# All-pairs dot products: TensorE's loop turned so that it begins with products and ends with transposes

## What was changed

The order within a turn becomes products of unit k-2, then transposes of unit k, for the four units of the turn. The Ifs and the three small products are gone, the loop has 16 turns, and two units of products lie behind it. In front, units -2 and -1 are multiplied from zeros that VectorE writes into both slots of xt_sb (in four memsets); their results are overwritten. The slots of x_sb are numbered by the unit, and the counts that other engines wait for are shifted to match. The two blocks left out here only remove the tile zeros and an empty line.

```diff
     TURNS = GROUPS // BG
     PBODY = XS
-    S0 = XS - 1
+    AHEAD = 2
     PTURNS = UNITS // PBODY
-    WARM, N = 3, 512
-    assert GU % XS == GU % XTS == PBODY % XS == PBODY % XTS == PARTS * PBODY % GS == GP % GS == 0
+    N = 512
+    assert AHEAD == XTS and GU % XS == GU % XTS == PBODY % XS == PBODY % XTS == PARTS * PBODY % GS == GP % GS == 0
     assert UNITS == PTURNS * PBODY and GROUPS == TURNS * BG
     N0 = sum(F - 1 - i for i in range(HF))
...
         def products(k):
             return gram_ps[:, k % GS, 0:J * MP].rearrange("p (j m) -> p j m", m=MP)
+        def of_part(k, part):
+            return xt_sb[:, k % XTS, :].rearrange("d (q s c) -> d s q c", q=Q, s=PARTS)[:, part, :, :]
         def store(eng, done, n, begin, end):
             eng.dma_start(out_groups[n, :, begin:end], rows[:, n % RS, begin:end]).then_inc(done, 16)
...
                 for k in range(GU):
                     if n * GU + k >= XS:
                         sp.wait_ge(transposed, 2 * STEPS * (n * GU + k - XS + 1))
-                    sp.dma_start(x_sb[:, (k + S0) % XS, :], x_units[n, k]).then_inc(loaded[(k + S0) % XS], 16)
+                    sp.dma_start(x_sb[:, k % XS, :], x_units[n, k]).then_inc(loaded[k % XS], 16)
             for n in range(len(STORE_AT), GROUPS - 1):
                 sp.wait_ge(packed, (n + 1) * NP)
                 store(sp, stored[n % RS], n, 0, NOUT)
...
         @block.tensor
         def _(pe):
             def transpose_unit(turn, k):
-                slot = (k + S0) % XS
-                pe.wait_ge(loaded[slot], 16 * (turn + (k >= 0)))
+                pe.wait_ge(loaded[k % XS], 16 * (turn * (PBODY // XS) + k // XS + 1))
                 for n in range(STEPS):
-                    pe.wait_ge(moved, 2 * (STEPS * (turn * PBODY + S0 + k) + n) + 2)
+                    pe.wait_ge(moved, 2 * (STEPS * (turn * PBODY + k + AHEAD - 1) + n) + 2)
                     pe.sem_inc(begun, 1)
                     for t in range(TB):
                         c = (n * TB + t) * D
                         for half in range(2):
                             p0 = half * HP
-                            last = nc.tensor.transpose(xt_ps[:, n, half, t, :], x_sb[p0:p0 + HP, slot, c:c + D],
+                            last = nc.tensor.transpose(xt_ps[:, n, half, t, :], x_sb[p0:p0 + HP, k % XS, c:c + D],
                                                        ident[p0:p0 + HP, p0:p0 + HP])
                             if t == TB - 1:
                                 last.then_inc(transposed, 1)
             def gram_unit(turn, k):
-                pe.wait_ge(moved, 2 * STEPS * (turn * PBODY + S0 + k + 2))
+                pe.wait_ge(moved, 2 * STEPS * (turn * PBODY + k + 1 + AHEAD))
                 for part in range(PARTS):
                     n = k * PARTS + part
-                    pe.wait_ge(evicted, (turn * PBODY + S0 + 1) * PARTS + n + 1)
+                    if k < 0:
+                        pe.wait_ge(zeroed, n + PARTS * AHEAD + 1)
+                    pe.wait_ge(evicted, (turn * PBODY + AHEAD) * PARTS + n + 1)
                     for m in range(MP):
                         for j0, i0 in ((0, 0), (F, HF)):
                             for q in range(Q):
...
                                                         xt_sb[:, k % XTS, c + i0:c + F], start=True, stop=True)
                     last.then_inc(grams, 1)
-            pe.wait_ge(zeroed, 1)
-            for n in range(WARM):
-                nc.tensor.matmul(gram_ps[:, 0, 0:BLK], zeros[:, :], zeros[:, 0:BLK], start=True, stop=True)
-            with pe.Fori(0, PTURNS + 1) as turn:
-                with pe.If(turn > 0):
-                    for k in range(-S0, 0):
-                        transpose_unit(turn, k)
-                        gram_unit(turn, k - 1)
-                with pe.If(turn < PTURNS):
-                    pe.wait_ge(ident_ready, 1)
-                    transpose_unit(turn, 0)
-                    pe.wait_ge(zeroed, 2)
-                    gram_unit(turn, -1)
-            gram_unit(PTURNS, -1)
+            with pe.Fori(0, PTURNS) as turn:
+                for k in range(PBODY):
+                    gram_unit(turn, k - AHEAD)
+                    if k == 0:
+                        pe.wait_ge(ident_ready, 1)
+                    transpose_unit(turn, k)
+            for k in range(PBODY - AHEAD, PBODY):
+                gram_unit(PTURNS - 1, k)
         @block.scalar
         def _(act):
-            act.sem_inc(moved, 2 * STEPS * (S0 + 1))
+            act.sem_inc(moved, 2 * STEPS * AHEAD)
             for u in range(UNITS):
                 dst = xt_sb[:, u % XTS, :].rearrange("d (q h c n t) -> d n h q c t", q=Q, h=2, n=STEPS, t=TB)
                 for n in range(STEPS):
                     for half in range(2):
                         act.wait_ge(transposed, 2 * (STEPS * u + n) + half + 1)
-                        if n == half == 0 and u >= XTS - 1:
-                            act.wait_ge(grams, PARTS * (u - XTS + 2))
+                        if n == half == 0 and u >= XTS - AHEAD:
+                            act.wait_ge(grams, PARTS * (u - XTS + 1 + AHEAD))
                         src = xt_ps[:, n, half, :, :].rearrange("d t (c q) -> d q c t", q=Q)
                         nc.scalar.copy(dst[:, n, half, :, :, :], src).then_inc(moved, 1)
                 if u % GU == GU - 1 and u // GU in STORE_AT:
...
         @block.vector
         def _(dve):
-            nc.vector.memset(zeros[:, :], 0.0).then_inc(zeroed, 1)
-            nc.vector.memset(xt_sb[:, XTS - 1, :], 0.0).then_inc(zeroed, 1)
-            dve.sem_inc(evicted, GS + PARTS * (S0 + 1))
+            for k in range(AHEAD):
+                for part in range(PARTS):
+                    nc.vector.memset(of_part(k, part), 0.0).then_inc(zeroed, 1)
+            dve.sem_inc(evicted, GS + PARTS * AHEAD)
             nc.vector.memset(square[:, :, J * HF:SQ], 0.0).then_inc(padded, 1)
             def evict_group(turn, g):
                 for k in range(GP):
-                    dve.wait_ge(grams, (turn * BG + g) * GP + PARTS + k + 1)
+                    dve.wait_ge(grams, (turn * BG + g) * GP + PARTS * AHEAD + k + 1)
                     if k == 0 and not (known(turn) and turn == 0):
                         dve.wait_ge(swapped, turn * BG + g - 1)
                     nc.vector.tensor_copy(gram_sb[:, g, :, k * MP:(k + 1) * MP], products(k)).then_inc(evicted, 1)
-                dve.wait_ge(evicted, GS + PARTS * (S0 + 1) + (turn * BG + g + 1) * GP)
+                dve.wait_ge(evicted, GS + PARTS * AHEAD + (turn * BG + g + 1) * GP)
                 if not (known(turn) and turn == 0):
                     dve.wait_ge(packed, (turn * BG + g - QS + 1) * NP)
```

More of the change, by code:

```diff
@@ L99, in build @@
         ident = sb("ident", [P, P])
-        zeros = sb("zeros", [P, P])
         xt_ps = ctx.enter_context(nc.psum_tensor("xt_ps", [P, STEPS, 2, TB, HP], fp32))
```

## The program it belongs to

```python
NUM_FEATURES = 64
_IU, _JU = np.triu_indices(NUM_FEATURES, k=1)
gram = jnp.einsum('bfd,bgd->bfg', x, x)
return gram[:, _IU, _JU]
```

## The kernel as it stood

| | us |
|---|---|
| median of 3 runs (lowest, highest) | 233.47 (231.58, 233.93) |
| the profiled execution, its own time | 234.98 |
| its span in the trace | 233.1 |
| TensorE products, line 230 | 111.5 busy |
| TensorE transposes, line 216 | 80.7 busy |
| ScalarE copies, line 262 | 131.7 busy |
| VectorE evictions, line 291 | 69.4 busy |
| GpSimd packing, line 155 | 120.7 busy |
| TensorE, all | 187.4 busy (80%) |

### Its profile

The page is one execution under the profiler, slowest core; times in us unless marked ns, Lnnn a source line. Parts: engine busy times, 40 slices in busy tenths (PEclk is TensorE's granted clock), DMA queues, the critical chain, the costliest instruction groups (busy, mean ns, idle before and its releaser), DMA issues. The chain is left out here.

```text
span 233.1 us, 22580 instructions
## 1 busy us (share of the span) xinstructions
PE 187.4 (80%) x10374; PEld 177.6 (76%) x10374; DVE 126.6 (54%) x155; ACT 136.5 (59%) x271; POOL 121.4 (52%) x515
## 2 busy tenths in 40 slices
PE   2682859989898989898999999989988787959500
PEld 2582758989898989898989898989888786959400
DVE  3010218493848484847575757566656646391760
ACT  2333335766776767676767676777766565744350
POOL 1000000939392939393939393949484764819250
PEclk9999779999999999999999999999999999997965
DMA  6978166999999999999999999999999999999961
GB/s 236 423 271 335 30 228 225 388 318 398 387 398 373 332 421 426 419 364 417 426 384 329 418 426 427 375 422 416 409 429 425 422 403 410 382 360 421 421 253 47
DMA packets 11970, 83.85 MB, mean 360 GB/s; under 512 B 1328, under 2 KB 1712, under 8 KB 3760
## 3 DMA queue, kind: packets, MB, share of 16 engines
q1 hardware_dynamic: 10512, 74.13, 80.7%
q10 hardware_dynamic: 1440, 9.50, 10.0%
HBM read 67.11 MB, written 16.52 MB: 359 GB/s over the span
## 5 line engine op out<-in xcount | busy, mean ns | idle before, releaser
L262 ACT COPY xt_sb<-xt_ps 128x512 f32<-128x512 f32 x256 | 131.7, 600 | 83.2 <-PE xt_ps L216 83.0
L155 POOL COPY rows<-square 128x78 f32<-128x78 f32 (+32 forms) x509 | 120.7, 294 | 103.1 <-DVE square L297 102.4
L291 DVE COPY gram_sb<-gram_ps 128x384 f32<-128x384 f32 x128 | 69.4, 551 | 95.6 <-PE gram_ps L230 91.5
L230 PE MATMUL gram_ps<-xt_sb 128*32 128x64 f32 (+1 forms) x8320 | 111.5, 212 | 8.3 <-issue 8.0
L230 PEld LDWEIGHTS gram_ps<-xt_sb 128*32 128x32 f32 x8320 | 103.6, 114 | 13.4 <-issue 8.6
L216 PE MATMUL xt_ps<-ident,x_sb 64*128 64x64 f32 x2048 | 80.7, 230 | 22.1 <-DMA x_sb<-x 10.5
L216 PEld LDWEIGHTS xt_ps<-ident,x_sb 64*128 64x128 f32 x2048 | 72.6, 143 | 26.7 <-issue 25.4
L297 DVE STREAM_TRANSPOSE square<-gram_sb 128x3072 f32<-128x3072 f32 (+2 forms) x17 | 54.1, 3188 | 1.7
L155 ACT COPY rows<-square 128x32 f32<-128x32 f32 (+13 forms) x14 | 3.5, 258 | 4.2 <-issue 3.8
L237 PE MATMUL gram_ps<-zeros 128*128 128x32 f32 x6 | 1.5, 404 | 1.1 <-DVE zeros L281 1.1
L155 DVE COPY rows<-square 128x126 f32<-128x126 f32 (+6 forms) x7 | 2.2, 310 | 0.3
## 6 DMA issues: line engine op xcount, KB each, us to landing
x_sb<-x SPq DMA_DIRECT2D x64, 1024.0 KB, 8.6
out<-rows ACTq DMA_DIRECT2D x9, 1008.0 KB, 9.4
out<-rows SPq DMA_DIRECT2D x6, 1008.0 KB, 18.7
out<-rows SPq DMA_DIRECT2D x1, 370.5 KB, 2.7
out<-rows SPq DMA_DIRECT2D x1, 248.0 KB, 3.1
out<-rows ACTq DMA_DIRECT2D x1, 207.0 KB, 2.8
out<-rows SPq DMA_DIRECT2D x1, 182.5 KB, 6.8
```

The lines of the kernel that those rows point to most:

```text
L155: copy(dst, src).then_inc(done, 1)
L230: last = nc.tensor.matmul(products(n)[q * BLK:(q + 1) * BLK, j0:j0 + F - i0, m], xt_sb[:, k % XTS, c + i0:c + i0 + HF], xt_sb[:, k % XTS, ...
L262: nc.scalar.copy(dst[:, n, half, :, :, :], src).then_inc(moved, 1)
L291: nc.vector.tensor_copy(gram_sb[:, g, :, k * MP:(k + 1) * MP], products(k)).then_inc(evicted, 1)
```

## Expected

The prediction took the DMA engines as always busy, with room for 3% more speed. From 233.5 us it took 2 us for the middle and 2 us for the start, and added 0.5 us at the end: 230.0 us, range 226.0 to 234.5 us.

## Measured

Change in run time: -3.4%.

The kernel after takes 224.78 us (median, 223.78 to 225.87) and the kernel before, run beside it, 232.86 us (231.58 to 233.93): 8.1 us less, ratio 0.9656 with a 95% interval of 0.9585 to 0.9727. The two profiled executions have spans of 233.1 and 223.0 us, so the traces have to explain 10.1 us.

The account below looks back on a forecast made before the run.

Parts of the forecast that it names:

- The new body keeps one back edge and loses both Ifs; 0.2 us saved in each turn.: TensorE's steady loop: fewer jumps save 0.2 us in each of about 15 turns, so 3 us.
- ScalarE's copies are early enough, so I read the gaps as jumps.: TensorE's steady loop: gaps of 0.57 and 0.18 us per four units come from back edge and If, not ScalarE.
- Room for 3% in DMA: of 3 us saved in the middle, 2 us are kept.: Steady middle: DMA, busy at 402 to 409 GB/s, has room for 3% more speed, so 2 us of 3 are kept.
- The stop of 1.24 us goes, the clock is higher, 2 us saved at the start.: Start: early products let code come in and raise the clock; 2 us saved, while the 4.22 us stop stays.
- Two units of products behind the loop: 0.5 us more.: End: two units of products instead of one stand behind the loop as new code on the path, 0.5 us more.
- the slowest case of the forecast: First turn and behind loop: each stops like the 4.22 us one, Ifs gain nothing; 237.5 us; over 1% slower 0.16.

## Afterwards

### Why the prediction was right in its direction and wrong in its size

Forecast were 230.0 us and a range of 226.0 to 234.5 us; measured were 224.8 us against 232.9 us, 1.2 us under the range. Faster was right; the forecast gain was 3.5 us and the measured one 8.1 us. The main cause of the outcome is that TensorE stands still less, in two places. Its loop no longer stops at its jumps, which had cost 0.78 us in each turn: its back edge (the jump from the end of the loop to its start) now lies behind transposes and the Ifs are gone. And the transposes of unit 5 begin at 30.2 instead of 36.3 us, 6.1 us earlier, about half of it because the first turn runs straight through its code and the rest together with the added unit of products on zeros. Of the first kind (11.2 us between the transposes of unit 5 and of unit 63, the steady middle) the DMA engines took 6.2 us back: with most stores left out of both kernels, their distance grew from 8.1 to 17.2 us.

- **"The new body keeps one back edge and loses both Ifs; 0.2 us saved in each turn."** This step failed. A turn went from 11.82 to 11.04 us, so 0.78 us: the back edge stayed, but its cost went. TensorE's sequencer executes the jumps and hands the engine its instructions. During transposes a unit takes 1.15 us for 32 pairs of weight load and matmul (36 ns each) and the sequencer gets ahead; during products it takes 1.6 us for 128 pairs (12.5 ns each) and there is no lead. The trace has the jump executed at 91.9 us while transposes run until 92.64 us, where the old one was executed at 118.1 us, together with the last products, and the next work began at 118.89 us. Three runs bear it out. A straight loop without Ifs, with products still last, keeps 0.45 us at every back edge; with the edge set between two halves of a unit's products it is 0.39 us; with two Ifs added to the new loop behind transposes it is nothing. That the length of the instructions makes the lead is read from the times of the branches and was not tested alone. So I had asked how many jumps are left, where I should have asked what stands ahead of them. The Trainium skill, "TensorE: Matmul & The Clock Gate", section "Architectural detail: the array is 16× 32×32, not 1× 128×128", gives TensorE a queue of 64 entries. In the trace some 20 pairs of transposes, 40 instructions, were still to be worked off when the jump was executed (an estimate, 0.74 us at 36 ns each), which is within 64; no run here measured the depth of the queue.
- **"ScalarE's copies are early enough, so I read the gaps as jumps."** Right. The rows named ScalarE as releaser; the copies ahead of the gap at 118.89 us ended at 118.28 us, and two always-true Ifs and the back edge, moved behind transposes, make no gap with the same copies, and the 8.8 us of such waits fell to 0.4 us.
- **"Room for 3% in DMA: of 3 us saved in the middle, 2 us are kept."** The mechanism was right. So was nearly the room: 3% of the 177.8 us of the middle is 5.3 us, and 5.0 us were kept. (The figures behind the 3% give more, 426 over 402 to 409 GB/s is 4 to 6%, but the new kernel's best 50 us reached 419 GB/s.) What was undersized is the saving, which should have filled that room: between the transposes of unit 5 and of unit 63 it was 11.2 us (measured without most stores) instead of 3 us; waits for x, apart from the first one, rose from 5.7 to 12.2 us. The straight loop without Ifs and with products last took 173.1 us for this stretch, the new kernel 172.8 us, the old one 177.8 us. The Ifs had made 0.30 us of the gaps of a turn and the back edge 0.45 us. So the 0.30 us of the Ifs (14.5 turns, 4.4 us) came through, and the 0.45 us per turn of the back edge brought next to nothing more with the stores in place.
- **"The stop of 1.24 us goes, the clock is higher, 2 us saved at the start."** By its effect on the time this term was the most undersized, 2 us for 6.1 us, and only a part of its mechanism was right. The stop didn't go (1.41 us, and 3.88 us for that of 4.22 us). The clock was higher, as forecast: the first transposes took 1.22 instead of 1.97 us, and up to the transposes of unit 5 the same work kept TensorE busy for 18.1 instead of 19.8 us, 1.8 us less. What the forecast lacked is the code of the first turn. The old turn 0 jumps over three units and comes back for them; 8 packets of code came in the first 40 us, against 5 in the new kernel, and the stops up to unit 5 made 9.2 us, against 5.9 us. The wait that I read as the first x was lengthened too: x was complete at 6.99 us instead of 5.95 us, most likely because a code packet for that jump came in its midst. A straight first turn without an If to jump over, with all else as it was, gave 3.1 us of the 6.1 us, by 1.2 us at the first x and 2.2 us of stops, with 5 packets. The other 3.0 us came only in the new kernel, with one more unit of products run on zeros ahead of the first x: 2.1 us less busy time and 1.0 us less of stops. How much of this hangs on the clock at the first transposes is open: the new kernel with two Ifs added had them at 1.97 us, like the old one, and yet needed only 17.4 us of busy time up to unit 5 and started it at 30.29 us.
- **"Two units of products behind the loop: 0.5 us more."** Off by 0.5 us only, and that partly by luck. A stop came, 4.02 us long and on TensorE's last stretch, as only the slowest case of the forecast had it, but from unit 63's transposes to the end it was 20.0 us instead of 18.9 us. The straight loop, which has no such stop, needs 20.0 us too, as it waits for its stores: in the new kernel the stop lies beside that wait. Without most stores the stretch is 15.8 instead of 14.4 us.

In sum, by the traces: 6.1 us + 5.0 us - 1.0 us = 10.1 us between the two profiled executions; the medians are 8.1 us apart. Of the strongest slow case (one more long stop each in the straight first turn and behind the loop, no gain from the Ifs) only the stop behind the loop came, and it cost next to nothing.

### What to carry to other kernels

Put the back edge and the Ifs of an engine's loop behind its longest instructions, where its sequencer has a lead, and not behind a run of very short ones; the view of the loop's source line shows when the jump is executed against the work around it. That is worth its full size only where the transfers have room: with the stores in place the 0.45 us of the back edge brought 0.3 us in the whole middle. Before you price such a gain, work out what DMA must then carry: here 4.19 MB of loads and 1.03 MB of stores in a turn of 11.04 us would be 473 GB/s, and 419 GB/s was the most over 50 us. An engine that starts earlier is worth its time even in such a kernel, since the transfers start earlier as well. And look at the first turn by itself: an If that jumps over code there makes that code arrive late, here with 8 packets instead of 5.

### What the runs showed of the hardware that was not expected

- A back edge cost TensorE 0.45 us behind products, 0.39 us inside them and nothing behind transposes, though the branch took the same 207 to 209 ns in each.
- TensorE's code came in packets of 16 KB, 5 to 8 of them in the first 40 us and none from 40 to 195 us, so the loop's 1,280 instructions stayed in place. In the new kernel's first turn each missing piece stopped TensorE for 0.3 to 3.9 us, and the stop ended 1.3 to 1.5 us after its packet. Behind the loop the stop was 3.4 to 4.75 us in the three kernels that had it with the stores in flight and 1.31 us without them.
- A jump to code that wasn't there took 5.27 us, where a back edge took 0.21 us.
- The releaser that a row names need not be the cause: the gap at 118.89 us was put down to ScalarE's copies, which had ended 0.6 us before.
- Loads and stores together reached 419 GB/s over 50 us on one core, in four of the kernels. The Trainium skill, "DMA: Bandwidth & Descriptors", section "Where 436 GB/s comes from", gives about 358 GB/s as the HBM limit of one core, which binds transfers such as these, and 435 GB/s as the ceiling of the fabric; these traces, of a kernel on one core, pass the first and stay under the second.
